# Edge stages of a graph network: place lists loaded to all partitions and compared on VectorE, four messages to a pass

### Which function is being tuned?

```python
# layer 0, 4 heads of 32 (the self loops are added in another stage)
e = leaky_relu(a_src[src] + a_dst[dst], 0.2)
e = exp(e - segment_max(e, dst)[dst])
out = segment_sum(h[src] * (e / segment_sum(e, dst)[dst])[:, :, None], dst)
...
# layer 1, one head of 256
scores = h_src @ a_s + h_tgt @ a_t
mx = maximum(segment_max(scores, tgt), -1e9)
ex = exp(scores - mx[tgt])
agg = segment_sum(h_src * (ex / (segment_sum(ex, tgt)[tgt] + 1e-10))[:, None], tgt)
```

### What was edited?

The place list of a group is loaded by a broadcast DMA into all 128 partitions (`place_all`, 8 KB each) rather than into one row. VectorE makes `node_of` from it with one comparison per four steps; the spreading matmuls and ScalarE's two passes are gone. VectorE's order becomes: the comparison for the next group, the four additions, then the preparation of four later steps, where before it went step by step. In the stage with four heads one product makes the messages of four steps. VectorE's loop leaves out the last two groups, which follow unrolled.

```diff
-        place_row = sb("place_row", [1, 2, G * P], BF16)
-        away = sb("away", [P, 2, Q * P])
+        place_all = sb("place_all", [P, 2, G * P], BF16)
...
-                    nc.sync.dma_start(place_row[:, p, :], c.local_rows[:, bass.ds(g * G * P, G * P)]).then_inc(placed[p], 16)
+                    nc.sync.dma_start(place_all[:, p, :], c.local_rows[:, bass.ds(g * G * P, G * P)].broadcast_to([P, G * P])).then_inc(placed[p], 16)
...
+                def node_one_hots(g, q, p):
+
+                    if not (isinstance(g, int) and g == 0 and q < 2):
+                        dve.wait_ge(scored, g * (G // Q) + q - 1)
+                        dve.sem_inc(passed_dve, 1)
+                    v.tensor_scalar(node_of[:, q % 2, :], place_all[:, p, q * Q * P:(q + 1) * Q * P], c.ramp_col[:, 0:1], None, ALU.is_equal).then_inc(node_of_made, 1)
...
-                        def prepare(q, s):
-
-                            k = q * Q + s
+                        def prepare(q):
+
                             if multi:
                                 if q >= 2:
-                                    one_hot = plain_hot(q, s)
-                                message = v.tensor_tensor(msg[:, q % 2, s, 0:HEADS * HC].rearrange("p (h c) -> p h c", h=H),
-                                                          rows[:, p, k, 0:HEADS * HC].rearrange("p (h c) -> p h c", h=H),
-                                                          weight[:, 0:H, k:k + 1].broadcast_to([P, H, HC]), ALU.mult)
+                                    for s in range(Q):
+                                        one_hot = plain_hot(q, s)
+                                    one_hot.then_inc(hot_made, 1)
+                                v.tensor_tensor(msg[:, q % 2, :, 0:HEADS * HC].rearrange("p s (h c) -> p s h c", h=H),
+                                                rows[:, p, q * Q:(q + 1) * Q, 0:HEADS * HC].rearrange("p s (h c) -> p s h c", h=H),
+                                                weight[:, 0:H, q * Q:(q + 1) * Q].rearrange("p h (s o) -> p s h o", o=1).broadcast_to([P, Q, H, HC]), ALU.mult).then_inc(msg_made, 1)
                             else:
-                                one_hot = v.tensor_scalar(hot[:, q % 2, s, :], c.ramp_row[:, :], place[:, p, k:k + 1], weight[:, 0, k:k + 1], ALU.is_equal, ALU.mult)
...
+                                for s in range(Q):
+                                    k = q * Q + s
+                                    one_hot = v.tensor_scalar(hot[:, q % 2, s, :], c.ramp_row[:, :], place[:, p, k:k + 1], weight[:, 0, k:k + 1], ALU.is_equal, ALU.mult)
+                                one_hot.then_inc(hot_made, 1)
...
+                            if next_placed is not None:
+                                node_one_hots(g + 1, q, 1 - p)
                             for s in range(Q):
...
                                 v.tensor_tensor(acc[:, bass.ds(n * width, width)], acc[:, bass.ds(n * width, width)], ring[s][:, 0:width], ALU.add).then_inc(added, 1)
-                                if q + 2 < G // Q:
-                                    prepare(q + 2, s)
+                            if q + 2 < G // Q:
+                                prepare(q + 2)
...
-                def node_one_hots(g, q):
-
-                    act.wait_ge(place_spread, g * (G // Q) + q + 1)
-                    nc.scalar.activation(away[:, q % 2, :], spread_bank[q % 2][:, :], ACT.Abs, bias=c.minus_ramp[:, 0:1]).then_inc(away_made, 1)
-                    act.wait_ge(away_made, g * (G // Q) + q + 1)
-                    nc.scalar.activation(node_of[:, q % 2, :], away[:, q % 2, :], ACT.Relu, bias=c.ones[:, 0:1], scale=-1.0).then_inc(node_of_made, 1)
...
-                    nc.tensor.matmul(spread_bank[q % 2][:, :], c.ones_bf[0:1, :], place_row[:, p, q * Q * P:(q + 1) * Q * P], start=True, stop=True).then_inc(place_spread, 1)
```

More of the change, by code:

```diff
@@ L539, in edge_stage @@
         passed, passed_sp, passed_pe = sem("passed"), sem("passed_sp"), sem("passed_pe")
-        place_spread, node_of_made, scored = sem("place_spread"), sem("node_of_made"), sem("scored")
+        node_of_made, scored, passed_dve = sem("node_of_made"), sem("scored"), sem("passed_dve")
         z_made, z_turned, zt_made, scan0_made, row_f, start_f_made, col_f = (sem(s) for s in (
@@ L549, in edge_stage @@
         hot_made, msg_made, msg_w_made, summed, added = (sem(s) for s in ("hot_made", "msg_made", "msg_w_made", "summed", "added"))
-        set_up, away_made, parts_made, dst_summed = (sem(s) for s in ("set_up", "away_made", "parts_made", "dst_summed"))
-        spread_bank = [c.bank[0], c.bank[1]]
+        set_up, parts_made, dst_summed = (sem(s) for s in ("set_up", "parts_made", "dst_summed"))
         s_bank, t_bank = c.bank[2], c.bank[3]
@@ L635, in _, with group @@
                         rest = dst_rest[:, :]
-                with groups(dve) as pair:
-                    for p in range(2):
-                        g = pair * 2 + p
+                def node_one_hots(g, q, p):
[3 more added lines that the diff above has]
+                    v.tensor_scalar(node_of[:, q % 2, :], place_all[:, p, q * Q * P:(q + 1) * Q * P], c.ramp_col[:, 0:1], None, ALU.is_equal).then_inc(node_of_made, 1)
+                def group(g, pair, p, next_placed):
+                    if True:
                         def plain_hot(q, s):
@@ L725, in _ @@
                         dve.wait_ge(weight_made, g + 1)
-                        def prepare(q, s):
-                            k = q * Q + s
+                        def prepare(q):
                             if multi:
                                 if q >= 2:
-                                    one_hot = plain_hot(q, s)
-                                message = v.tensor_tensor(msg[:, q % 2, s, 0:HEADS * HC].rearrange("p (h c) -> p h c", h=H),
-                                                          rows[:, p, k, 0:HEADS * HC].rearrange("p (h c) -> p h c", h=H),
-                                                          weight[:, 0:H, k:k + 1].broadcast_to([P, H, HC]), ALU.mult)
-                            else:
-                                one_hot = v.tensor_scalar(hot[:, q % 2, s, :], c.ramp_row[:, :], place[:, p, k:k + 1], weight[:, 0, k:k + 1], ALU.is_equal, ALU.mult)
[L738 to L742, removed]
+                                    for s in range(Q):
[4 more added lines that the diff above has]
+                                                weight[:, 0:H, q * Q:(q + 1) * Q].rearrange("p h (s o) -> p s h o", o=1).broadcast_to([P, Q, H, HC]), ALU.mult).then_inc(msg_made, 1)
+                            else:
+                                for s in range(Q):
+                                    k = q * Q + s
+                                    one_hot = v.tensor_scalar(hot[:, q % 2, s, :], c.ramp_row[:, :], place[:, p, k:k + 1], weight[:, 0, k:k + 1], ALU.is_equal, ALU.mult)
+                                one_hot.then_inc(hot_made, 1)
@@ L744, in _ @@
                         for q in range(2):
-                            for s in range(Q):
-                                prepare(q, s)
+                            prepare(q)
+                        if next_placed is not None:
+                            dve.wait_ge(placed[1 - p], next_placed)
+                            dve.sem_inc(passed_dve, 1)
                         for q in range(G // Q):
@@ L755, in _, with group @@
                                 v.tensor_tensor(acc[:, bass.ds(n * width, width)], acc[:, bass.ds(n * width, width)], ring[s][:, 0:width], ALU.add).then_inc(added, 1)
-                                if q + 2 < G // Q:
-                                    prepare(q + 2, s)
+                            if q + 2 < G // Q:
+                                prepare(q + 2)
+                dve.wait_ge(placed[0], 64)
+                for q in range(G // Q):
+                    node_one_hots(0, q, 0)
+                with dve.Fori(0, NG // 2 - 1) as pair:
+                    group(pair * 2, pair, 0, 64 * (pair + 1))
+                    group(pair * 2 + 1, pair, 1, 64 * (pair + 2))
+                group(NG - 2, NG // 2 - 1, 0, 32 * NG)
+                group(NG - 1, NG // 2 - 1, 1, None)
             @block.scalar
             def _(act):
-                prime(act, node_of_made)
-                def node_one_hots(g, q):
-                    act.wait_ge(place_spread, g * (G // Q) + q + 1)
-                    nc.scalar.activation(away[:, q % 2, :], spread_bank[q % 2][:, :], ACT.Abs, bias=c.minus_ramp[:, 0:1]).then_inc(away_made, 1)
-                    act.wait_ge(away_made, g * (G // Q) + q + 1)
-                    nc.scalar.activation(node_of[:, q % 2, :], away[:, q % 2, :], ACT.Relu, bias=c.ones[:, 0:1], scale=-1.0).then_inc(node_of_made, 1)
-                def group(g, p, more):
+                def group(g, p):
                     act.wait_ge(dropped_spread, g + 1)
@@ L784, in group @@
```

(12 more changed lines are left out.)

### What did one profiled run look like?

How to read it: one execution, slowest core, us unless ns; L and a number is a source line. 1 busy time by engine, 2 the same in 40 slices (tenths; PEclk the granted TensorE clock), 3 DMA queues, 4 the chain that set the end, 5 groups by cost and what they waited for, 6 DMA issues and landing times. The chain is left out here.

```text
span 7547.8 us, 106503 instructions
## 1 busy us (share of the span) xinstructions
PE 4832.5 (64%) x22062; PEld 3503.3 (46%) x22063; DVE 4490.9 (60%) x16110; ACT 2411.1 (32%) x5002; POOL 3687.7 (49%) x3783
## 2 busy tenths in 40 slices
PE   1577777777777478857656666666666314699950
PEld 1455555555555245546533343343343114599950
DVE  3477677677677767745566666666666644333333
ACT  0533333333333134424432333333333334232210
POOL 1177777777776200001157777777777216100036
PEclk5755555555555689978867777777777655799975
DMA  4322222222222521123434444444444453222236
GB/s 66 101 58 59 59 58 59 59 58 59 59 58 50 150 78 65 68 90 129 139 100 108 108 107 108 108 107 107 108 107 108 138 192 133 71 69 69 69 119 192
DMA packets 536568, 707.45 MB, mean 94 GB/s; under 512 B 140734, under 2 KB 415422, under 8 KB 536158
## 3 DMA queue, kind: packets, MB, share of 16 engines
q0 software_dynamic: 152768, 385.59, 19.7%
q1 hardware_dynamic: 371718, 309.72, 13.7%
q10 hardware_dynamic: 11776, 9.46, 0.4%
HBM read 549.60 MB, written 154.84 MB: 93 GB/s over the span
## 5 line engine op out<-in xcount | busy, mean ns | idle before, releaser
L609 POOL DMA_INDIRECT ea_rows<-a_table,ea_src_now x1664 | 1587.5, 954 | 760.2 <-issue 492.8
L609 POOL DMA_INDIRECT eb_rows<-b_table,eb_src_now x1664 | 1582.4, 951 | 564.4 <-issue 471.0
L856 PE MATMUL bank<-ea_msg,ea_hot 128*128 128x136 f32 x3328 | 1136.1, 497 | 85.6 <-DVE ea_msg L733 83.7
L856 PE MATMUL bank<-eb_rows,eb_hot 128*128 128x257 f32 x3328 | 1068.9, 458 | 83.7 <-DVE eb_hot L737 82.6
L856 PEld LDWEIGHTS bank<-ea_msg,ea_hot 128*128 128x128 f32 x3328 | 881.5, 330 | 206.4 <-issue 103.8
L755 DVE TENSOR_TENSOR b_sums<-b_sums,bank 128x257 f32 x1664 | 703.7, 423 | 242.5 <-PE bank L856 202.9
L755 DVE TENSOR_TENSOR a_sums<-a_sums,bank 128x136 f32 x1664 | 489.4, 294 | 390.7 <-PE bank L856 344.9
L856 PEld LDWEIGHTS bank<-eb_rows,eb_hot 128*128 128x128 f32 x3328 | 584.5, 213 | 271.4 <-issue 111.7
L2158 POOL DMA_INDIRECT co_y<-y_rows,co_place x196 | 190.7, 973 | 866.5 <-DVE co_place L2166 804.4
L737 DVE TENSOR_SCALAR eb_hot<-ramp_row,eb_place,eb_weight 128x128 f32<-128x128 f32 x1664 | 567.3, 362 | 13.3 <-ACT eb_weight L779 11.3
L1464 POOL TENSOR_TENSOR x_hp<-x_hp,hp_b_out 128x1792 f32<-128x1792 f32 x14 | 55.4, 3955 | 1039.1 <-DMA x_hp<-x 1039.1
(11 more groups left out here) (445 smaller groups left out, 8278.1 us busy)
## 6 DMA issues: line engine op xcount, KB each, us to landing
ea_rows<-a_table,ea_src_now POOLq DMA_INDIRECT x1664
eb_rows<-b_table,eb_src_now POOLq DMA_INDIRECT x1664
ex_xs<-routed SPq DMA_DIRECT2D x204, 128.0 KB, 2.0
y_rows<-ex_y SPq DMA_DIRECT2D x204, 128.0 KB, 1.7
swt<-st_swt SPq DMA_DIRECT2D x14, 1792.0 KB, 6.5
hp_swt<-swt SPq DMA_DIRECT2D x14, 1792.0 KB, 11.5
b_table<-hp_rows SPq DMA_DIRECT2D x14, 903.0 KB, 6.4
hf_h<-b_table SPq DMA_DIRECT2D x14, 903.0 KB
```

Of the source, the lines that this page charges most:

```text
L609: nc.gpsimd.indirect_dma_start(rows[:, p, s, :], None, table, bass.IndirectOffsetOnAxis(ap=src_now[:, p, s:s + 1], axis=0)).then_inc(gathe ...
L856: nc.tensor.matmul(ring[k % Q][:, 0:width], hot[:, k // Q % 2, k % Q, :], rhs, start=True, stop=True).then_inc(summed, 1)
```

### How long did it take before?

| what | before |
|---|---|
| median of three runs | 7550.22 us |
| profiled execution, span | 7547.8 us |
| PE / DVE / ACT / POOL busy | 64% / 60% / 32% / 49% |
| `ea` gathers (L609), 1,664 | 1587.5 us busy, 954 ns each |
| `eb` gathers (L609), 1,664 | 1582.4 us busy, 951 ns each |
| `ea_hot` (L642), 1,664 | 302 ns each |
| `ea_msg` (L733), 1,664 | 285 ns each |
| `eb_hot` (L737), 1,664 | 362 ns each |
| `ea_away` (L766), 416 | 687 ns each |
| granted TensorE clock, 1000 to 1500 us and 4500 to 5000 us | 0.50 and 0.77 |
| DMA share, the same stretches | 0.26 and 0.41 |

### What happened to the run time?

New time over old: 1.0082, so slower.

The kernel takes 7611.19 us after the change (median of four runs, 7604.84 to 7615.16) against 7549.1 us before (four runs). The ratio is 1.0082, with a 95% interval of 1.0068 to 1.0096: slower by 0.8%.

The account below looks back on a forecast made before the run. The prediction took GpSimd's indirect gathers to pace both edge stages, untouched by the change. It summed 7550 + 4 for the two last groups + 6 for overruns = 7560 us, range 7530 to 7640, with 0.50 on the same time.

Parts of the forecast that it names:

- GpSimd's gathers pace both stages, 1.26 us each.: Both edge stages: gather 954 or 951 ns plus 305 ns gap; a group of 32 takes 40.3 or 40.2 us.
- None of its instructions is touched. What the change moves runs beside it.: Both edge stages: GpSimd hardly ever waits for a buffer; spreading matmuls, ScalarE passes and VectorE work run beside its gathers.
- The first stage's VectorE work gets no longer, 3.0 to 3.4 us for four steps.: First stage: now 3.31 us; spread's 0.65 us goes, comparison adds 0.25 to 0.6, three of four product starts go.
- The second stage's four steps grow from 2.6 to 3.2 to 3.5 us and use up the idle time before the scores.: Second stage: additions in a row cost 2 to 5 us more a group, against 4.2 us idle; just about fits.
- The last group of each stage gets some 2 us longer.: End of both edge stages: the last group stands alone; 4 us for the two together in the sum.
- The broadcast load does no harm.: Place list load: adds 1 MB a group to DMA engines that are 26 to 41% busy; no time charged.
- The 6 us for overruns of the second stage: Term of the sum: 6 us for overruns, where second-stage VectorE work just about fits its idle time.
- The worse way: Second stage: group grows past 40.2 us by 1 to 2 us in each of 52 groups, 7600 to 7650 us.
- The better way: First stage really paced by VectorE and TensorE: shorter steps free up to 0.4 us in 52 groups, 7525 us.

### Why was the prediction right on the bottleneck and wrong on what reaches it?

**The cause.** The change makes the first edge stage 49 us longer, because the message product of four steps (683 ns, both inputs in SBUF) holds up the GpSimd gathers that pace it. The mean gather went from 954 to 984 ns; 1,664 of them took 47.8 us more. With the weights moved to PSUM, so that the same product reads one SBUF input, the gathers were back at 953 ns, and the kernel took 7563.6 us, where it takes 7611.19 after the change. With the merged product alone put in the kernel before, it took 7627.47 us beside 7550.27. The second stage adds 9.3 us, 8.0 of them in its gathers; in the trace most of these 8.0 us are gathers that meet the new comparison, but no run takes it away alone.

- *GpSimd's gathers pace both stages, 1.26 us each.* Right as to the bottleneck. A gather's median, 944 ns, and the 305 ns before it stayed; the first stage grew by what its gathers grew.
- *"None of its instructions is touched. What the change moves runs beside it."* This is the step that failed. The instructions of one engine were taken as fixed in length whatever the other does. The trace before already had the sign: gathers reached 1107 ns against a median of 944, and some of 0.99 to 1.04 us lay where a narrow product ran. The forecast had no term for it; it measured 47.8 us in the first stage and 8.0 in the second.
- *The first stage's VectorE work gets no longer, 3.0 to 3.4 us for four steps.* Missed by little. It measured 1055.06 - 1051.57 = 3.49, where 3.31 was the time before: an addition follows another every 0.52 us, since 0.23 us pass between the end of one and the start of the next, and the forecast charged nothing in this stage for additions in a row. It fits in the gathers' time all the same, 80.5 us for two groups with the weights in PSUM, but with little to spare: with the product also cut in four, 0.2 us more in each set of four steps, two groups took 82.5 us and the kernel 7623.0 beside 7565.51 before the change, with no gather held.
- *The second stage's four steps grow from 2.6 to 3.2 to 3.5 us and use up the idle time before the scores.* Right in kind: they measured 4525.55 - 4521.98 = 3.57 us in the timeline, and the idle time before the scores fell from 101.8 to 4.9 us in 1,000. Additions there follow every 0.65 us, where 0.47 was assumed. But the stage did not grow by this: its gathers took 8.0 us more, and the stretch from the first to the last of them grew by as much.
- *The last group of each stage gets some 2 us longer.* Nearly right: from the last gather's start to the last addition it is 38.1 us after 36.5, and 38.9 after 37.6.
- *The broadcast load does no harm.* Right in so far as the DMA share rose from 0.26 to 0.32 and the gathers were at 953 ns with the load in place.
- *The time, 7560 us, range 7530 to 7640.* The measured time lies in the range by luck, since the term that made it was not in the sum, and the centre was 51 us low. The 6 us for overruns of the second stage came near its 9.3, but through longer gathers and not through VectorE. The worse way named ended at 7600 to 7650 us through the second stage; that time came, through the first stage and another cause. The better way, a first stage paced by VectorE and TensorE, was not it either: with no gather held, the first stage's gathers took 2090.9 us from first to last, after 2093.4.

### What carries over to other kernels?

When GpSimd's indirect DMAs pace a stage, look at what VectorE runs beside them: here a product of two SBUF inputs holds a gather that starts under it until it ends. So merging such products saved 0.2 us of VectorE's time in four steps and cost the gathers 48 to 75 us in a stage of 1,664. Cutting them again did not help where VectorE was left with no time to spare. Put one input in PSUM if a bank is free. And where two engines have nearly the same period, measure how long after its input's arrival each group starts. A constant 1.6 us says that the consumer waits for the gathers; a growing delay says that the consumer is the slower one, though the gathers are stopped by it only once they wait for a buffer, here up to 3.5 us at a time when the delay had reached 26 us.

### What did the runs show of the hardware?

- A gather's wait is sharp: the product's end less the gather's start less 0.13 us, for products of 683 ns, up to 0.48 us, in 154 gathers of the kernel after the change. In that kernel a product that starts 0.1 to 0.2 us after the gather costs it 0.08 us at most. The Trainium skill's page SBUF — State Buffer, section SBUF: two separate sides, says that whichever of the two starts first, a DVE instruction with two SBUF inputs or a GpSimd instruction that reads SBUF, gets the shared pair of ports for the whole instruction. By that rule a product that starts under a running gather would be held until its end; here the product at 1054.46 us kept its 0.68 us beside a gather from 1054.34 to 1055.35, so the trace agrees with it for the gather's side alone.
- Two or four products in a row can hold a gather as one: 0.55 us in the run with four, up to 1850 ns for a gather. With a one-hot between two products a gather was held for 0.29 us, to the end of the second. Other gathers got in between two products of such a run. What decides this is open.
- A comparison over 512 bf16 values with one tensor input in SBUF (0.35 us) holds a gather too: 1.24 us in place of 0.95, when it starts 0.07 us after the gather.
- The loss is not an average over chance meetings. Groups start when gathers land, so the same gather meets the same product in group after group: in the kernel after, gathers of 1.41 us come again after 42.5 and 40.0 us, in turn, from 1001 to 1291 us. With the same product the gathers of the first stage were busy 75 us longer in the old order of work and 48 in the new one.
- Still open in part are the 13 us that the kernel with weights in PSUM keeps above the one before. Its second stage is 9.9 us longer (2135.6 after 2125.7), and the gathers there took 1591.0 us after 1582.4; no run isolates the comparison that they meet.
